# FFN weights rounded by ScalarE and clipped by VectorE in PSUM after their transpose, with the pieces of all batches placed anew

**Trace summary.** How to read it: one execution, slowest core, us unless ns; L and a number is a source line. 1 busy time by engine, 2 the same in 40 slices (tenths; PEclk the granted TensorE clock), 3 DMA queues, 4 the chain that set the end, 5 groups by cost and what they waited for, 6 DMA issues and landing times.

```text
span 783.1 us, 12359 instructions
## 1 busy us (share of the span) xinstructions
PE 738.4 (94%) x3705; PEld 429.3 (55%) x3733; DVE 612.2 (78%) x1075; ACT 480.0 (61%) x873; POOL 600.9 (77%) x698
## 2 busy tenths in 40 slices
PE   8988979999999999999999999999999999999993
PEld 7554544656456654566546663566545664544451
DVE  3777878778987798877888789877987778779546
ACT  4254646656765676656766567655766667666835
POOL 6466748785987789875987869966998859888845
PEclk9999999999999999999999999999999999999998
DMA  7441312233332423323332332323332333022211
GB/s 227 121 138 28 82 42 83 69 95 88 89 94 58 109 76 102 84 62 98 86 99 65 95 96 69 109 55 95 86 106 69 84 93 92 31 57 57 66 41 54
DMA packets 56577, 65.58 MB, mean 84 GB/s; under 512 B 25664, under 2 KB 27712, under 8 KB 56512
## 3 DMA queue, kind: packets, MB, share of 16 engines
q1 hardware_dynamic: 55664, 62.68, 29.5%
q0 software_dynamic: 784, 2.10, 1.0%
q10 hardware_dynamic: 64, 0.02, 0.0%
HBM read 20.71 MB, written 8.39 MB: 37 GB/s over the span
## 4 chain that ended last, share of the span: by engine, by line
PE 49%; POOL 21%; issue 10%; DVE 6%; ACT 6%; SPq 3%; POOLq 3%; DMA 1%; ACTq 0%; DVEq 0%
POOL prob_sum L1180 18%; PE front_bank L387 9%; PE s_bank L437 8%; PE oz_bank L493 8%; PE st_bank L474 8%; PE tail_bank L387 8%; SPq L354 3%; ACT probs L776 2%; PE oz_bank L519 2%; POOLq L1196 2%; POOL x_tok L1205 2%; DVE row_max L965 2%; PE front_bank L394 1%; PE tail_bank L596 1%; POOLq L1194 1%
## 5 line engine op out<-in xcount | busy, mean ns | idle before, releaser
L776 ACT ACTIVATE probs<-st_bank 128x512 f32<-128x512 f32 x512 | 296.0, 594 | 179.6 <-PE st_bank L474 173.4
L965 DVE TENSOR_REDUCE row_max<-s_bank 128x1 f32<-128x512 f32 x480 | 317.0, 680 | 54.5 <-PE s_bank L437 52.7
L1180 POOL TENSOR_TENSOR prob_sum<-prob_sum,probs 128x512 f32<-128x512 f32 x248 | 311.0, 1287 | 5.2 <-ACT probs L776 5.1
L1180 POOL TENSOR_TENSOR prob_sum<-probs 128x512 f32<-128x512 f32 x128 | 161.4, 1285 | 77.7 <-PE oz_bank L519 52.6
L437 PE MATMUL s_bank<-k_stack,q_stack 96*128 96x512 f32 x480 | 212.9, 443 | 8.3 <-DVE row_max L965 7.6
L474 PE MATMUL st_bank<-q_stack,k_stack 98*128 98x512 f32 x512 | 207.4, 407 | 3.3 <-ACT probs L776 2.0
L437 PEld LDWEIGHTS s_bank<-k_stack,q_stack 96*128 96x128 f32 x480 | 90.4, 188 | 125.0 <-issue 69.7
L493 PE MATMUL oz_bank<-probs,v_tok 128*32 128x512 f32 x1024 | 132.0, 605 | 0.8 <-issue 0.3
L474 PEld LDWEIGHTS st_bank<-q_stack,k_stack 98*128 98x128 f32 x512 | 97.3, 191 | 31.6 <-ACT probs L776 13.1
L493 PEld LDWEIGHTS oz_bank<-probs,v_tok 128*32 128x32 f32 x1024 | 23.1, 108 | 53.0 <-issue 46.3
L1192 POOL TENSOR_TENSOR rs<-mv,small 128x1 f32<-128x1 f32 x64 | 12.3, 192 | 50.3 <-DVE mv L1022 50.3
(11 more groups left out here) (189 smaller groups left out, 1022.1 us busy)
## 6 DMA issues: line engine op xcount, KB each, us to landing
q_stack<-q_parts SPq DMA_DIRECT2D x348, 64.0 KB, 2.0
x_tok<-in_L_attn_x SPq DMA_DIRECT2D x36, 256.0 KB, 2.9
y_sb<-in_L_attn_x SPq DMA_DIRECT2D x28, 256.0 KB, 2.8
out<-z_sb SPq DMA_DIRECT2D x28, 256.0 KB, 2.3
k_stack<-k_parts SPq DMA_DIRECT2D x84, 64.0 KB, 2.0
q_stack<-o_lo SPq DMA_DIRECT2D x24, 64.0 KB, 2.0
probs<-in_L_attn_Wq SPq DMA_DIRECT2D x1, 1024.0 KB, 7.3
prob_sum<-in_L_attn_Wo POOLq DMA_DIRECT2D x4, 256.0 KB, 4.1
```

Source lines behind the costliest of these rows:

```text
L776: nc.scalar.activation(probs[:, kt, j, :], st_bank[:, j % 2, :], ACT.Exp, scale=SCALE).then_inc(exp_done, 1)
L965: nc.vector.tensor_reduce(row_max[:, i % 2, j * QT + qt:j * QT + qt + 1], s_bank[:, qt % 2, :], AX_X, ALU.max).then_inc(max_done, 1)
L1180: nc.gpsimd.tensor_tensor(prob_sum[:, j, :], first, probs[:, kt, j, :], ALU.add).then_inc(sum_done, 1)
```

**Old kernel.**

| | us |
|---|---|
| median of 3 runs | 787.29 (787.06 to 788.59) |
| the profiled execution | 784.89 |
| its span in the profile | 783.1 |
| TensorE (PE) busy | 738.4 (94%) |
| VectorE (DVE) busy | 612.2 (78%) |
| GpSimd (POOL) busy | 600.9 (77%) |
| ScalarE (ACT) busy | 480.0 (61%) |

**Computes.**

```python
def attn(x, Wq, Wk, Wv, Wo):            # x (8, 512, 512)
    q = heads(x @ Wq, 16); k = repeat(heads(x @ Wk, 4), 4); v = repeat(heads(x @ Wv, 4), 4)
    p = softmax(q @ k.T / sqrt(32))
    return merge(p @ v) @ Wo

def ffn(x, weight, bias):               # weight (512, 512)
    w_scale = clip(max(abs(weight), axis=1), 1e-8, None) / 127
    w_q = clip(round(weight / w_scale), -128, 127)
    x_scale = maximum(max(abs(x), axis=2) / 127, 1e-12)
    x_q = clip(round(x / x_scale), -128, 127)
    return (x_q @ w_q.T) * x_scale * w_scale + bias

x = layernorm(x + attn(x, Wq, Wk, Wv, Wo))
x = layernorm(x + ffn(x, weight, bias))
```

**Change tried.** ScalarE multiplies each weight block by its inverse scale and adds the rounding constant (`round_weight`), TensorE transposes the unclipped block, and VectorE clips it in the PSUM bank (`clip_weight`); ScalarE then copies it to `w_int`, as before. The four identities are scaled by ScalarE. The pieces of all three tables, and those of the weights, stand at new units. The excerpt leaves out table rows of the same kind as those shown; "..." marks them.

```diff
...
-FIRST_V_PE = (2, 3, 4)
-FIRST_AT = dict(v_act=4, vt_pe=6, vt_act=5, max_pe=0, max_act=0, max_dve=0, stack_act=5)
+FIRST_V_PE = (2, 4, 5)
+FIRST_AT = dict(v_act=5, vt_pe=6, vt_act=6, max_pe=0, max_act=0, max_dve=0, stack_act=4)
...
-PV_AT = (15, 19, 23, 23, 28, 31, 39, 39, 47, 51, 54, 55, 61, 63, 72, 72)
+PV_AT = (15, 19, 23, 23, 28, 28, 39, 39, 48, 50, 54, 55, 62, 63, 72, 72)
...
 MIDDLE = dict(
...
-    wo_pe=((9, 12, 16), (18, 20, 21, 22), (32, 34), (41, 42, 43)),
-    load_sp=(7, 16, 27, 34),
...
-    unround_act=(22, 32, 43, 49),
-    turn_sp=(18, 30, 46, 50),
...
-    ffn_pe=(30, 35, 49, 56),
...
-    rstd2_pool=(36, 41, 54, 63),
-    norm2_act=(33, 40, 54, 63))
...
+    wo_pe=((10, 12, 16), (18, 19, 20, 21), (33, 34), (39, 41, 43)),
+    load_sp=(3, 17, 32, 35),
...
+    unround_act=(19, 30, 38, 49),
+    turn_sp=(19, 33, 45, 46),
...
+    ffn_pe=(29, 35, 49, 57),
...
+    rstd2_pool=(35, 46, 57, 63),
+    norm2_act=(35, 46, 55, 63))
 FIRST = dict(
-    front_pe={Q3: (7, 8), 0: (10,), 1: (11,), 2: (13,), 3: (14,), K: (15, 17, 18, 19), Q0: (24, 25), V: (28, 30), VT: (33,), Q1: (38, 42, 43), Q2: (46, 50)},
...
-    max_lo_dve=(11, 26, 43, 60),
...
+    front_pe={Q3: (7, 9), 0: (10,), 1: (11,), 2: (12,), 3: (14,), K: (15, 16, 17, 20), Q0: (24, 25), V: (28, 30), VT: (36,), Q1: (40, 41, 43), Q2: (48, 49)},
...
+    max_lo_dve=(14, 25, 44, 60),
...
 LAST = dict(
...
-    turn_sp=(16, 32, 49, 61),
...
-    ffn_pe=(29, 38, 53, 60),
...
-    norm2_act=(37, 47, 62, 63))
...
+    turn_sp=(20, 34, 47, 52),
...
+    ffn_pe=(29, 38, 52, 59),
...
+    norm2_act=(36, 50, 60, 63))
...
-WO_HI_ACT = (1, 2, 5, 8)
-WEIGHT_DVE = (7, 17, 36, 41)
-WEIGHT_T_PE = (12, 26, 41, 43)
-WEIGHT_LOAD_SP = (0, 3, 23, 42)
-DIAGONAL_DVE, SPREAD_SCALES = 44, 48
-
-LAST_WO_PE = (45, 58, 63)
-
-
-
-LAST_STEPS = dict(res1=0, rstd1=2, norm1=2, maxx=6, round=6, bias=21, xqt=2, xq=7, ffn=4, rescale=12, res2=14, rstd2=36, norm2=42)
+WO_HI_ACT = (3, 4, 5, 9)
+WEIGHT_DVE = (5, 21, 28, 38)
+WEIGHT_ROUND_ACT = (7, 24, 30, 40)
+WEIGHT_T_PE = (7, 27, 34, 47)
+WEIGHT_CLIP_DVE = (16, 28, 34, 48)
+WEIGHT_INT_ACT = (16, 28, 38, 51)
+WEIGHT_LOAD_SP = (3, 4, 19, 30)
+SPREAD = dict(diagonal=39, spread=54, copy=63)
+
+LAST_WO_PE = (45, 47, 58)
+
+
+
+LAST_STEPS = dict(res1=1, rstd1=5, norm1=1, maxx=5, round=4, bias=10, xqt=1, xq=4, ffn=2, rescale=10, res2=11, rstd2=25, norm2=50)
 LAST_TILE = 2
-LAST_PV = {12: 62, 13: 62, 14: 62}
+LAST_PV = {12: 61, 13: 62, 14: 63}
 def last_tail():
@@ -607,7 +610,7 @@
                 last.then_inc(w_bcast, 1)
             def weight_transpose(o):
-                pe.wait_ge(w_clipped, o + 1)
+                pe.wait_ge(w_rounded, o + 1)
                 if o == 0:
                     pe.wait_ge(front_lo, SPLIT_AT[Q2] + 1)
                 wait(pe, w_t_read, o)
@@ -664,7 +667,7 @@
                             weight_transpose(t)
                         if not front and t < QT - 1 and u == LAST_WO_PE[t]:
                             last_out_proj(t, 0, 2)
-                    if not tail and u == SPREAD_SCALES:
+                    if not tail and u == SPREAD["spread"]:
                         spread_scales()
             pe.wait_ge(consts_set, 2)
@@ -845,6 +848,17 @@
                 act.wait_ge(rs2_done, b * QT + t + 1)
                 nc.scalar.activation(w["z"], w["z"], ACT.Identity, bias=rs2[:, t, 2:3], scale=rs2[:, t, 1:2]).then_inc(out_done, 1)
+            def round_weight(o):
+                raw = w_turn[o % 2]
+                act.wait_ge(w_stat_done, 2 * o + 2)
+                nc.scalar.activation(raw, raw, ACT.Copy, bias=ROUND, scale=w_stat[:, 2, o:o + 1]).then_inc(w_rounded, 1)
+
+            def diagonal_scales():
+                act.wait_ge(w_stat_done, 2 * KC)
+                act.wait_ge(w_t_done, KC - 1)
+                for o in range(KC):
+                    nc.scalar.activation(y_sb[:, o * P:(o + 1) * P], ident[:], ACT.Copy, scale=w_stat[:, 1, o:o + 1]).then_inc(w_diag_done, 1)
+
             def segment(b, p, front, tail):
                 plan = plan_of(front, tail)
                 for u in range(UNITS):
@@ -883,14 +897,18 @@
                             unround_x(b - 1, t)
                         if tail and u == plan["norm2_act"][t]:
                             normalize2(b - 1, t)
-                        if not tail and u == WEIGHT_T_PE[t] + 1:
-                            act.wait_ge(w_t_done, t + 1)
+                        if not tail and u == WEIGHT_ROUND_ACT[t]:
+                            round_weight(t)
+                        if not tail and u == WEIGHT_INT_ACT[t]:
+                            act.wait_ge(w_clipped, t + 1)
                             nc.scalar.activation(w_int[:, :, t * P:(t + 1) * P], tail_bank.rearrange("p (c o) -> p c o", c=KC), ACT.Copy,
                                                  bias=-ROUND).then_inc(w_t_read, 1)
                         if not tail and u == WO_HI_ACT[t]:
                             act.wait_ge(wo_in, 16 * NKV)
                             nc.scalar.copy(wo_hi[:, t, :], wo_raw[:, t, :]).then_inc(wo_hi_done, 1)
-                    if not tail and u == SPREAD_SCALES + 1:
+                    if not tail and u == SPREAD["diagonal"]:
+                        diagonal_scales()
+                    if not tail and u == SPREAD["copy"]:
                         act.wait_ge(w_bcast, 1)
                         nc.scalar.copy(w_scale[:], tail_bank).then_inc(w_t_read, 1)
@@ -1068,16 +1086,10 @@
                                         ALU.mult).then_inc(w_stat_done, 1)
                 dve.wait_ge(w_stat_done, 2 * o + 1)
                 nc.vector.reciprocal(w_stat[:, 2, o:o + 1], w_stat[:, 1, o:o + 1]).then_inc(w_stat_done, 1)
-                dve.wait_ge(w_stat_done, 2 * o + 2)
-                nc.vector.tensor_scalar(raw, raw, w_stat[:, 2, o:o + 1], ROUND, ALU.mult, ALU.add).then_inc(w_rounded, 1)
-                dve.wait_ge(w_rounded, o + 1)
-                nc.vector.tensor_scalar(raw, raw, ROUND + QMAX, ROUND + QMIN, ALU.min, ALU.max).then_inc(w_clipped, 1)
-
-            def diagonal_scales():
-                dve.wait_ge(w_t_done, KC - 1)
-                for o in range(KC):
-                    nc.vector.tensor_scalar(y_sb[:, o * P:(o + 1) * P], ident[:], w_stat[:, 1, o:o + 1], None,
-                                            ALU.mult).then_inc(w_diag_done, 1)
+
+            def clip_weight(o):
+                dve.wait_ge(w_t_done, o + 1)
+                nc.vector.tensor_scalar(tail_bank, tail_bank, ROUND + QMAX, ROUND + QMIN, ALU.min, ALU.max).then_inc(w_clipped, 1)
             def segment(b, p, front, tail):
                 plan = plan_of(front, tail)
@@ -1120,8 +1132,8 @@
                             statistics2(b - 1, t)
                     if not tail and u in WEIGHT_DVE:
                         prepare_weight(WEIGHT_DVE.index(u))
-                    if not tail and u == DIAGONAL_DVE:
-                        diagonal_scales()
+                    if not tail and u in WEIGHT_CLIP_DVE:
+                        clip_weight(WEIGHT_CLIP_DVE.index(u))
             for n, value in enumerate((-0.5, LN_EPS, -1.0)):
                 last = nc.vector.memset(small[:, n:n + 1], value)
```

More of the change, by code:

```diff
@@ L52 @@
 WARM = (5, 3, 2)
-PV_AT = (15, 19, 23, 23, 28, 31, 39, 39, 47, 51, 54, 55, 61, 63, 72, 72)
+PV_AT = (15, 19, 23, 23, 28, 28, 39, 39, 48, 50, 54, 55, 62, 63, 72, 72)
 MIDDLE = dict(
[L57 to L66, removed]
-    max_lo_dve=(11, 26, 43, 60),
-    o_hi_act=(12, 31, 46, 57),
-    o_lo_dve=(14, 34, 46, 62),
-    wo_pe=((9, 12, 16), (18, 20, 21, 22), (32, 34), (41, 42, 43)),
-    load_sp=(7, 16, 27, 34),
[L72 to L77, removed]
-    unround_act=(22, 32, 43, 49),
-    turn_sp=(18, 30, 46, 50),
-    bias_pool=(27, 39, 44, 53),
-    load_x_sp=(1, 4, 5, 13),
-    ffn_pe=(30, 35, 49, 56),
-    rescale_dve=(30, 36, 49, 58),
-    res2_dve=(31, 36, 52, 60),
-    stats2_dve=(32, 37, 52, 61),
-    rstd2_pool=(36, 41, 54, 63),
-    norm2_act=(33, 40, 54, 63))
@@ L88 @@
-FIRST = dict(
-    front_pe={Q3: (7, 8), 0: (10,), 1: (11,), 2: (13,), 3: (14,), K: (15, 17, 18, 19), Q0: (24, 25), V: (28, 30), VT: (33,), Q1: (38, 42, 43), Q2: (46, 50)},
[L90 to L102, removed]
+    front_pe={Q3: (0, 1, 2, 3), 0: (6,), 1: (10,), 2: (13,), 3: (17,), K: (19, 21), Q0: (23, 24, 26, 27), V: (31, 32), VT: (34,), Q1: (35, 36), Q2: (44, 46)},
@@ new lines @@
+    front_act={Q3: 3, 0: 6, 1: 10, 2: 15, 3: 17, K: 21, Q0: 27, V: 32, VT: 32, Q1: 36, Q2: 48},
+    front_dve={Q3: 5, 0: 7, 1: 11, 2: 15, 3: 17, K: 21, Q0: 27, Q1: 37, Q2: 50},
+    sums_pe=(5, 19, 37, 53),
+    inv_act=(7, 18, 37, 53),
+    correct_dve=(8, 19, 38, 53),
+    scale_dve=(8, 23, 39, 55),
+    norm_dve=(9, 31, 41, 57),
+    max_pe=(10, 25, 42, 58),
+    max_hi_act=(10, 25, 44, 58),
+    max_lo_dve=(10, 25, 44, 60),
+    o_hi_act=(11, 32, 43, 62),
+    o_lo_dve=(13, 34, 46, 63),
+    wo_pe=((10, 12, 16), (18, 19, 20, 21), (33, 34), (39, 41, 43)),
@@ new lines @@
```

(68 more changed lines are left out.)

**Forecast.** TensorE was taken to bound most of the kernel, with VectorE stopping it during the first batch's weight preparation. Waits 4.5 us, clock 2.5 and middle batches zero gave 7 us: 780.3 us, between 775.0 and 786.5.

**Effect.** The edit saved 1.4% of the run time.

| | before, us | after, us |
|---|---|---|
| median | 787.94 (787.06 to 788.72, 4 runs) | 776.46 (775.12 to 780.57, 4 runs) |
| the profiled execution | 784.89 | 776.91 |
| its span | 783.1 | 774.8 |

The ratio is 0.9863, with a 95% interval of 0.9824 to 0.9903: 1.4% faster, clear of the noise. In later runs, beside the experiments, the whole change came to 777.13 us against 786.74 us before, ratio 0.9869 (0.9848 to 0.9891). The forecast was 780.3 us, 775.0 to 786.5.

The account below looks back on a forecast made before the run.

Parts of the forecast that it names:

- the term that was right: First batch's weight preparation: of TensorE's 5.1 us of waits on row maxima behind VectorE's work, some 4.5 us come back.
- The clock's refund: First batch: granted clock falls after TensorE's pauses, costing 3.0 us; some 2.5 us of that expected back.
- I count zero: Middle batches' new places, acting six times: under 2 us idle in each, so zero gain, about 3 us either way.
- The feared loss in the middle: Transposing DMA or residual load reaches TensorE 1.5 us later six times, costing 9 us: about 789 us; chance of slower 0.09.

**Why the forecast had the direction and one term right, and missed two others.**

**The main cause, and the term that was right.** The largest part of the gain, 6.0 of 10.3 to 10.8 us by the ratios, comes from VectorE's preparation of the weights in the first batch: its operations there were long, as GpSimd's adds held them, and TensorE waited behind them. The forecast read that TensorE waited 5.1 us there for row maxima that stood in VectorE's order behind the weights' preparation, and expected 4.5 us of that back. With the weights' work moved to ScalarE and PSUM and all places as before, that wait fell to 0.6 us and the kernel took 780.93 us against 786.31 (ratio 0.9924, 0.9899 to 0.9949), which is 5.4 us between the medians and 6.0 by the ratio. The term was somewhat too small: TensorE's transposes of the weights had also waited, 1.3 us, for a clip that VectorE no longer does in SBUF, and now waited 0.2. The waits on the chain were the right thing to count: VectorE's whole saving, 13 us of busy time, would have been too much.

**What made the operations long, which the forecast left open.** It is GpSimd. VectorE's multiplication of a weight block by its inverse scale, 3.77 us in the kernel before, began at 61.07 us, amid seven adds of GpSimd back to back, and ended at 64.84, 0.29 us after the last of them:

```profile
55.85 8.70 POOL L1180 TENSOR_TENSOR prob_sum<-prob_sum,probs 128x512 f32<-128x512 f32 x7
```

The adds take 1.24 us each (8.70 / 7), so the multiplication, 0.49 us elsewhere, stood behind at least two adds that began after it. Two other kernels have the same first batch up to there, the one with only the places of batches 1 to 7 changed and the one with the identities scaled later. Their multiplication and GpSimd's adds:

```profile
65.28 3.12 DVE L1073 TENSOR_SCALAR round_sb<-round_sb,x_scale 128x512 f32<-128x512 f32 x1
58.20 9.90 POOL L1181 TENSOR_TENSOR prob_sum<-prob_sum,probs 128x512 f32<-128x512 f32 x8
```

```profile
62.67 3.52 DVE L1072 TENSOR_SCALAR round_sb<-round_sb,x_scale 128x512 f32<-128x512 f32 x1
55.94 9.95 POOL L1180 TENSOR_TENSOR prob_sum<-prob_sum,probs 128x512 f32<-128x512 f32 x8
```

The duration differs each time, and the end is each time 0.3 us behind the last add of the row (68.40 and 68.10; 66.19 and 65.89). With nothing changed but the unit at which the four identities are scaled and spread, so that GpSimd was idle, they took 0.28 us each instead of up to 1.3, TensorE's wait fell from 5.1 to 2.3 us, and the kernel took 783.19 us against 786.31 (ratio 0.9957, 0.9936 to 0.9977). So some 3 of the 5.4 us that the weights' change gave were to be had without moving any work to another engine. That the held multiplication cost the rest is argued from its end times; it was not moved on its own. The Trainium skill, in "SBUF — State Buffer", section "Who interferes with whom", names this: `tensor_scalar` is among the VectorE operations that can enter a mode that uses the port pair shared with GpSimd, and "Whoever issues first gets the shared pair for the whole instruction". The trace agrees in kind: VectorE's clip in PSUM, at 0.69 us, stayed within 3%, ScalarE's scaling from SBUF to SBUF, at 0.39 us, within 5%, and VectorE's reductions kept their 0.68 us, even one that read the same weight block from SBUF amid the seven adds:

```profile
59.97 0.68 DVE L1064 TENSOR_REDUCE x_scale<-round_sb 128x1 f32<-128x512 f32 x1
```

For the multiplication the trace shows more than one add's worth of waiting.

**The clock's refund did not come.** The forecast added 2.5 us because the granted clock fell to its half level (1.2 of 2.4 GHz) behind each pause. The two pauses went and the clock was whole there, but it was halved elsewhere: 0.58 over 54 to 62 us in the changed kernel, behind pauses at 46 to 54 us in which TensorE waited for the parts of x and q (5.47 us busy of 8). Over 20 to 125 us the mean was 0.95 before and 0.95 after, and 0.93 with the weights' change alone. These are single executions, but over all those that the ratios count the mean granted clock was 0.986 before (35 executions) and 0.986 after (8), where 2.5 us would have raised it by 0.003. The term failed as it assumed that the half clock belongs to the pauses that one takes away, while it fell in other places of the same batch once they were gone.

It failed in a second way: the wait and the half clock are not two costs to be added. In the kernel with only the places of batches 1 to 7 changed, the first batch is as it was. There the multiplication took 3.12 us and the four identities 3.82, but the half clock fell for the most part while VectorE was held, and not behind the waits (the wait in 20 to 125 us, then two windows with the granted clock as the third number from the right):

```profile
PE s_bank L438 <- DVE row_max L966: 1.5, 2, 1.4
63.40:66.90 3.50, 3.50 (x10) 2.73 (x9) 3.22 (x5) 1.75 (x3) 3.50 (x4) 0.51 0.01 2
104.40:107.80 3.40, 3.33 (x8) 2.07 (x7) 3.40 (x4) 1.41 (x3) 3.37 (x3) 0.50 0.18 43
```

Slower matmuls filled time that was idle before, and the wait for row maxima was listed with 1.5 us instead of 5.1, although batch 1 began at 130.38 us against 129.90. A listed wait alone is thus no measure of what the held operations cost; the times of the kernels are.

**"I count zero" for the middle batches was wrong, by about 3.5 us.** The forecast took the 1.8 us of idle time in 90 of a middle batch for the most that new places could give back. With only the places of batches 1 to 7 changed the kernel took 782.82 us against 786.31 (ratio 0.9954, 0.9937 to 0.9972), and a middle batch fell from 90.36 to 89.58 us; three kernels with the old places had 90.35 to 90.38 us, three with the new ones 89.58 to 89.71 us (a fourth with the old ones, disturbed by one more half-clock stretch, 90.87). Idle time is no bound here: six batches became 4.7 us shorter while TensorE's listed waits fell from 11.0 to 9.8 us, and in the whole change they came to 11.5. Small delays between matmuls are counted as busy. The waits of the column sums for GpSimd's last add fell from twelve (6.7 us) to five (4.4 us), while those for row maxima grew from 1.8 to 5.0 us; which places brought the gain, and through what, stays open.

**The sum.** 4.5 for the wait, 2.5 for the clock and 0 for the middle made 7 us. Measured were 5.4 us for the weights' change, nothing to be seen of the clock and 3.5 for the middle, 8.9 us between the medians of the separate runs and 9.6 by their ratios (0.9924 x 0.9954). The whole change measured 9.6 to 11.5 us between the medians of two sets of runs, 10.3 and 10.8 by the ratios, so the forecast gain was about two thirds of the real one. It came that near by luck in part, since the clock's term was too large and the middle's too small. The new places of the first batch, of which it said nothing, show no gain: without them the kernel took 775.09 us against 777.13 with them. The feared loss in the middle, a DMA that reaches TensorE 1.5 us later in each batch, 9 us in all, did not come, though VectorE now waited for such a transfer, a residual load, in the six middle batches, which it did not before:

```profile
DVE y_sb L1035 <- DMA y_sb<-in_L_attn_x: 22.4, 6, 4.6
```

TensorE's waits for the transposing DMA came to 2.4 us over the six batches against 0.3, and the batches were shorter all the same.

**What to carry to other kernels.**

Where one instruction of VectorE takes several times as long in one place as in another with the same operands, lay GpSimd's timeline beside it before pricing it: held `tensor_scalar` operations from SBUF to SBUF can be cured by a unit at which GpSimd is idle, or by ScalarE and a PSUM operand (tried here only together), and what it is worth is the wait that they cause on the critical chain. Count a recovered clock only if no other pause nearby can halve it, and do not add it to a wait that it may fall into. And do not take the idle share of the bounding engine as the most that a new order can give: compare the time of a whole repeated batch.

**What was not expected of the hardware.**

A VectorE operation that had begun was held over several GpSimd adds, 3.77 us against 0.49, also over adds that started after it, instead of being let in between them. The scaled identities, 1.2 to 1.3 us each, were held by one add each; what makes the difference was not tried. And a half clock that vanished behind two waits (0.57 over 66 to 70 us, 0.75 over 105 to 110) came back behind others of about 1 us each (0.58 over 54 to 62 us), so that the mean over the batch did not move.
